# Shifted-window attention and MLP: scores transposed, softmax bound from a row sum, root sums folded to 32 rows and spread by transfers

**Profiler page.** How to read it: one execution, slowest core, us unless ns; L and a number is a source line. 1 busy time by engine, 2 the same in 40 slices (tenths; PEclk the granted TensorE clock), 3 DMA queues, 4 the chain that set the end, 5 groups by cost and what they waited for, 6 DMA issues and landing times.

```text
span 1060.1 us, 29727 instructions
## 1 busy us (share of the span) xinstructions
PE 932.7 (88%) x11164; PEld 485.8 (46%) x11164; DVE 884.3 (83%) x1771; ACT 691.8 (65%) x1009; POOL 836.5 (79%) x1033
## 2 busy tenths in 40 slices
PE   2799999999999999999999999999983988877950
PEld 2355555555555555555555555555541222222210
DVE  1699999999999999999999999999983468888775
ACT  0566766666666766666666666666642798877850
POOL 4589999899989999999989999999973046655565
PEclk9999999999999999999999999999997899999885
DMA  5212222222222222222222222222111368898875
GB/s 47 51 45 66 83 62 62 66 76 71 62 66 66 82 62 63 66 76 70 62 67 66 82 61 64 66 84 62 53 51 50 102 186 253 262 245 243 235 213 183
DMA packets 80529, 104.16 MB, mean 98 GB/s; under 512 B 33764, under 2 KB 35204, under 8 KB 80388
## 3 DMA queue, kind: packets, MB, share of 16 engines
q1 hardware_dynamic: 62420, 85.37, 28.4%
q0 software_dynamic: 17584, 16.90, 6.4%
q10 hardware_dynamic: 384, 0.00, 0.0%
HBM read 51.04 MB, written 34.28 MB: 80 GB/s over the span
## 4 chain that ended last, share of the span: by engine, by line
PE 52%; DVE 13%; issue 11%; DMA 10%; ACT 10%; POOL 2%; SPq 1%; DVEq 0%; POOLq 0%; ACTq 0%
PE bank L274 15%; DMA placed<-root_scratch 8%; PE bank L339 7%; PE bank L331 6%; PE bank L294 6%; PE bank L317 5%; PE bank L324 5%; DVE PT L407 4%; ACT r_a L394 4%; DVE smax L456 4%; ACT r_a L396 4%; PE bank L603 3%; PE bank L612 2%; DMA y<-Y 2%; PE bank L289 1%
## 5 line engine op out<-in xcount | busy, mean ns | idle before, releaser
L541 POOL TENSOR_SCALAR placed<-kn,const_sb 128x512 f32<-128x512 f32 x512 | 344.1, 697 | 21.8 <-DVE kn L498 21.7
L274 PE MATMUL bank<-placed,PT 128*32 128x144 f32 x4096 | 153.6, 291 | 22.9 <-DVE PT L407 6.0
L633 ACT ACTIVATE placed<-bank,fc_b 128x1024 f32<-128x1024 f32 x128 | 134.7, 1113 | 40.7 <-PE bank L603 40.6
L274 PEld LDWEIGHTS bank<-placed,PT 128*32 128x32 f32 x4096 | 116.9, 110 | 87.7 <-issue 60.9
L679 POOL TENSOR_TENSOR m_y<-placed,m_x 128x512 f32<-128x512 f32 x64 | 81.1, 1267 | 85.1 <-DVE placed L658 85.1
L294 PEld LDWEIGHTS bank<-placed,qm 128*32 128x32 f32 x4096 | 104.0, 109 | 80.1 <-issue 80.1
L294 PE MATMUL bank<-placed,qm 128*32 128x128 f32 x4096 | 138.4, 276 | 0.0
L555 POOL TENSOR_TENSOR x<-ln_z,xT 128x512 f32<-128x512 f32 x64 | 130.2, 2035 | 5.3
L519 POOL TENSOR_TENSOR o_sum<-OT 128x256 f32<-128x256 f32 x128 | 93.9, 733 | 45.0 <-DVE OT L439 44.9
L530 POOL TENSOR_SCALAR qm<-qn,rows_scale 128x512 f32<-128x512 f32 x128 | 89.7, 711 | 23.9 <-DVE qn L486 23.9
L603 PE MATMUL bank<-m_x,w 32*128 32x512 f32 x512 | 91.9, 684 | 16.8 <-DMA m_x<-x_scratch 10.0
(11 more groups left out here) (109 smaller groups left out, 1742.3 us busy)
## 6 DMA issues: line engine op xcount, KB each, us to landing
X<-x SPq DMA_DIRECT2D x64, 256.0 KB, 2.8
placed<-v_sb SPq DMA_DIRECT2D x512, 32.0 KB, 2.0
x_scratch<-x SPq DMA_DIRECT2D x64, 256.0 KB, 2.3
m_x<-x_scratch SPq DMA_DIRECT2D x64, 256.0 KB, 6.0
placed<-root_scratch POOLq DMA_DIRECT2D x64, 256.0 KB, 6.9
y<-Y SPq DMA_DIRECT2D x64, 256.0 KB, 5.1
root_scratch<-root SPq DMA_DIRECT2D x11, 64.0 KB
const_sb<-constants SPq DMA_DIRECT2D x1, 639.5 KB
```

The costliest lines, as they stand in the source:

```text
L274: mm = nc.tensor.matmul(bank[32 * g:32 * g + 32, 6 + n // 2, (n % 2) * VW:(n % 2 + 1) * VW], PT[:, st * 128 + g * 32:st * 128 + g * 32 + 3 ...
L541: last = nc.gpsimd.tensor_scalar(kblk[:, v % 2, :, j * N:(j + 1) * N], kn[:, v % 2, :].rearrange("p (w m) -> p w m", m=N), cst["c_mask_row ...
L633: nc.scalar.activation(hid[:, first:first + 2, :], h_pair(2 * t + p), ACT.Gelu, bias=fc1_b[:, 0:1]).then_inc(S["gelu_done"], 1)
```

**Timings so far.**

| quantity | value |
|---|---|
| median of 3 runs | 1062.13 us (1059.72 to 1062.27) |
| the profiled execution | 1061.98 us, span 1060.1 us |
| busy TensorE matmul (PE), share | 932.7 us, 88% |
| busy VectorE (DVE), share | 884.3 us, 83% |
| busy ScalarE (ACT), share | 691.8 us, 65% |
| busy GpSimd (POOL), share | 836.5 us, 79% |
| HBM read and written | 51.04 MB and 34.28 MB |

**Computes.**

```python
qkv = xw @ qkv_w.T + qkv_b                       # k has no bias
qn = q / jnp.maximum(jnp.linalg.norm(q, axis=-1, keepdims=True), 1e-12)
kn = k / jnp.maximum(jnp.linalg.norm(k, axis=-1, keepdims=True), 1e-12)
attn = jnp.einsum('whnd,whmd->whnm', qn, kn) * scale[None] + bias[None]
attn = jax.nn.softmax(attn, axis=-1)
out = jnp.einsum('whnm,whmd->whnd', attn, v) @ proj_w.T + proj_b
x = x + _layernorm(out, norm1_g, norm1_b)
h = jax.nn.gelu(x @ fc1_w.T + fc1_b, approximate=False) @ fc2_w.T + fc2_b
x = x + _layernorm(h, norm2_g, norm2_b)
```

**Change tried.**

- The keys' block is now the stationary operand of the score matmul and the masked queries' block the moving one, so that scores and exponentials come out with the key in the rows, and the value matmul takes them as they are. The transposes of the exponentials are gone.
- In place of each row's maximum a bound is used: ScalarE takes exp(score/4) in bf16, a bf16 matmul sums it over the keys, ScalarE takes Ln, and a second bf16 matmul adds -4 times that and the position bias to the scores in PSUM. ScalarE then exponentiates from PSUM.
- The three sums of squares (q, k, projection) become three matmuls with 32 output rows each, side by side in one bank. One Ln and one Exp over 96 rows give all roots, and three transfers from SBUF to SBUF copy each 32 rows to 128.
- VectorE copies q and k out of PSUM ahead of the roots; ScalarE copies the projection out. The residual add of the first norm moves from GpSimd to VectorE.
- The first norm's shift is added in the MLP stage: to the MLP's bias in the setup, and by GpSimd to the tile after the first MLP matmul has read it. The projection and first norm run at lag 4 and 5 instead of 3.

The core of the diff:

```diff
+            def row_sums_of(s, half):
+                wait(eng, "root_exp_ready", 2 * s + half + 1)
+                wait(eng, "lnrow_done", s)
+                nc.tensor.matmul(st_ps[96:128, :], row_sel[:, 32 * half:32 * half + 32], row_exp[:, half, :],
+                                 start=(half == 0), stop=(half == 1), skip_group_check=True).then_inc(S["row_ready"], 1)
+            def finish_of(s, half):
+                wait(eng, "lnrow_done", s + 1)
+                nc.tensor.matmul(s_ps[half], finish[:, cols(half)], shift[:, :], start=False, stop=True,
+                                 skip_group_check=True).then_inc(S["fin_ready"], 1)
...
-                nc.tensor.matmul(s_ps[half], query_sel[:, :], bias3[:, :], start=True, stop=False,
-                                 skip_group_check=True)
...
-                nc.tensor.matmul(st_ps, cst["c_head_ones"][:, :], sq_q[:, :], start=True, stop=True
-                                 ).then_inc(S["ssq_ready"], 1)
...
+                wait(eng, "ln_done", t)
+                if on(t, 0):
+                    wait(eng, "sqq_ready", t + 1)
+                    mm = nc.tensor.matmul(st_ps[0:32, :], cst["c_fold_head"], sq_q, start=True, stop=True,
+                                          skip_group_check=True)
+                    wait(eng, "sqk_ready", t + 1)
+                    mm = nc.tensor.matmul(st_ps[32:64, :], cst["c_fold_head"], sq_k, start=True, stop=True,
+                                          skip_group_check=True)
+                if on(t, A_LAG):
+                    wait(eng, "sqa_ready", t - A_LAG + 1)
+                    mm = nc.tensor.matmul(st_ps[64:96, :], cst["c_fold_chan"], sq_a, start=True, stop=True,
+                                          skip_group_check=True)
...
+                nc.scalar.activation(row_exp[:, half, :], s_ps[half], ACT.Exp, scale=0.25).then_inc(S["root_exp_ready"], 1)
...
+                nc.scalar.activation(shift[96:128, :], st_ps[96:128, :], ACT.Ln).then_inc(S["lnrow_done"], 1)
...
+                nc.scalar.activation(roots[rows, t % 2, :], st_ps[rows, :], ACT.Ln, scale=LN_SCALE, bias=sum_bias[rows, 0:1]
+                                     ).then_inc(S["ln_done"], 1)
...
+            spread = lambda first: roots[first:first + 32, t % 2, :].unsqueeze(1).broadcast_to([32, 4, COLS])
             if on(t, 0):
+                wait(eng, "roots_ready", t + 1)
+                wait(eng, "kn_done", t)
+                eng.dma_start(r_k, spread(32)).then_inc(S["rk_in"], 16)
+                wait(eng, "qn_done", t)
+                eng.dma_start(r_q, spread(0)).then_inc(S["rq_in"], 16)
...
-                nc.vector.transpose(PT[:, cols], P[:, cols]).then_inc(S["pt_ready"], 1)
...
-                nc.vector.tensor_reduce(smax[:, half, :], s_ps[half].rearrange("p (c m) -> p c m", m=N), AX_X, ALU.max
-                                        ).then_inc(S["max_done"], 1)
...
+                nc.vector.tensor_scalar(q_ev[:, t % 2, :], qa_ps, chan[:, BQ:BQ + 1], None, ALU.add
+                                        ).then_inc(S["qev_done"], 1)
...
+                nc.vector.tensor_copy(k_ev[:, t % 2, :], k_ps).then_inc(S["kev_done"], 1)
...
+                nc.vector.tensor_tensor(
+                    x1[:, s % 2, :].rearrange("p (i s r w) -> p i s r w", i=TILES, s=WS, r=WS), natural(ln_t),
+                    natural(xT[:, s % XT_RING, :]), ALU.add).then_inc(S["x1_ready"], 1)
...
-                nc.gpsimd.tensor_scalar(ln_z[:, :], ln_t[:, :], chan[:, G1:G1 + 1], x1_shift[:, 0:1],
-                                        ALU.mult, ALU.add).then_inc(S["z_done"], 1)
...
+                nc.gpsimd.tensor_scalar(m_x[:, s % X_RING, :], m_x[:, s % X_RING, :], ones[:, 0:1], y_shift[:, 0:1],
+                                        ALU.mult, ALU.add).then_inc(S["mx_shifted"], 1)
```

More of the change, by code:

```diff
@@ L40 @@
 VW = (BLOCKS + 1) * N
-ATTN_UNROLL = 6
+X_LEAD, LAST_LAG = 2, 5
+XT_RING = 7
+A_LAG = 4
 F_RING, X_RING = 18, 18
+WORK_SLOTS = 33
 GROUP = 6
@@ L82, in constants @@
             fold[gg * C:(gg + 1) * C, n, GROUPS * n + gg] = 1 / C
+    row_sel, finish = np.zeros((128, 2, 32), np.float32), np.zeros((128, 2, 128), np.float32)
+    for half in (0, 1):
+        row_sel[p, half, 8 * half + p // N] = row_sel[p, half, 16 + 8 * half + p // N] = 1
+        finish[96 + 8 * half + p // N, half, p] = -4
+        for n in range(3):
+            finish[32 * n + p % 32, half, p] = 1
     return {
-        "c_head_ones": same(HD),
+        "c_fold_head": (p[:, None] // HD == np.arange(32)[None] // 2).astype(np.float32),
+        "c_fold_chan": (p[:, None] // C == np.arange(32)[None] // HD).astype(np.float32) / C,
         "c_chan_mean": same(C) / C,
@@ L127, in window_block @@
         cst = {name: const_sb[0:rows, a:b] for name, (rows, a, b) in place.items()}
-        query_sel = sb("query_sel", [96, 128], BF16)
+        row_sel, finish = sb("row_sel", [128, 64], BF16), sb("finish", [128, 256], BF16)
         wq, wk, wv = (sb(n, [128, 128]) for n in ("wq", "wk", "wv"))
@@ L132, in window_block @@
         wp_nat, wp = sb("wp_nat", [128, 128]), sb("wp", [128, 128])
+        qk_cols = sb("qk_cols", [128, 2 * C])
         w1 = sb("w1", [4 * C, HIDDEN])
@@ L147, in window_block @@
         bias_q = sb("bias_q", [32, 32])
-        bias_rest = sb("bias_rest", [32, 32])
+        bias_key, bias_rest = sb("bias_key", [32, 32]), sb("bias_rest", [32, 32])
         bias_part = sb("bias_part", [32, 3, 32], BF16)
[L150 to L160, removed]
+        shift = sb("shift", [128, 512], BF16)
+        sum_bias, ln_eps, undo_bias = (sb(n, [128, 1]) for n in ("norm_bias", "ln_eps", "undo_bias"))
+        work = sb("work", [128, WORK_SLOTS * COLS])
+        def taker(region, slots):
+            free = iter(range(slots))
+            def take(n):
+                first = [next(free) for _ in range(n)][0]
+                return region[:, first * COLS:(first + n) * COLS].rearrange("p (u n) -> p u n", n=COLS)
+            return take
@@ new lines, in window_block @@
+        attn_buf = taker(work, WORK_SLOTS)
+        X, xT = attn_buf(2), attn_buf(XT_RING)
+        sq_q, sq_k, sq_a, r_q, r_k, r_a, qn, kn, o_sum, ln_t = (attn_buf(1)[:, 0, :] for _ in range(10))
+        q_ev, k_ev, a_ev = attn_buf(2), attn_buf(2), attn_buf(2)
+        P, On, OT, x1 = attn_buf(2), attn_buf(2), attn_buf(2), attn_buf(2)
+        roots = sb("roots", [96, 2, COLS])
+        row_exp = sb("row_exp", [128, 2, COLS], BF16)
+        v_sb = sb("v_sb", [64, 3, 2, 2, TILES * GROUPS, N])
@@ L166, in window_block @@
[L166 to L182, removed]
@@ L191, in window_block @@
         bank = ctx.enter_context(nc.psum_tensor("bank", [128, 8, 512], F32))
-        q_ps, k_ps, va_ps, st_ps = (bank[:, n, :] for n in range(4))
+        qa_ps, k_ps, v_ps, st_ps = (bank[:, n, :] for n in range(4))
         s_ps = [bank[:, 4, :], bank[:, 5, :]]
@@ L217, in carrier @@
             eng.sem_inc(S["pool_passed"], 1)
-        def schedule(eng, step, unroll, depth):
-            for t in range(STEPS + depth):
-                step(t // unroll, t % unroll)
         def on(t, lag):
[L226 to L245, removed]
-            if on(t, 0):
-                u = v % 2
-                wait(eng, "pv_ready", 2 * (t - 1))
-                wait(eng, "v_copied", t + 1)
+            return 0 <= t - lag < STEPS
@@ new lines, in attn_pe, with values_of @@
+        def attn_pe(eng, t):
+            cols = lambda i: slice(i * 128, (i + 1) * 128)
+            def row_sums_of(s, half):
[7 more added lines that the diff above has]
+                                 skip_group_check=True).then_inc(S["fin_ready"], 1)
+            def values_of(s, half):
+                wait(eng, "p_ready", 2 * s + half + 1)
+                wait(eng, f"v_in{s % 2}", BLOCKS * 16 * (s // 2 + 1))
+                wait(eng, "on_ready", 2 * s + half)
@@ L299, in attn_pe @@
+            if t == 3:
+                wait(eng, "bias_ready", 1)
             if on(t, 0):
                 wait(eng, "xT_ready", t + 1)
-                wait(eng, "qn_done", t)
-                nc.tensor.matmul(q_ps, wq[:, :], xt, start=True, stop=True).then_inc(S["q_ready"], 1)
-                wait(eng, "kn_done", t)
+                wait(eng, "aev_done", t - A_LAG)
+                nc.tensor.matmul(qa_ps, wq[:, :], xt, start=True, stop=True).then_inc(S["q_ready"], 1)
+            if on(t, 3):
+                row_sums_of(t - 3, 0)
@@ L305, in attn_pe @@
+            if on(t, 0):
+                wait(eng, "kev_done", t)
                 nc.tensor.matmul(k_ps, wk[:, :], xt, start=True, stop=True).then_inc(S["k_ready"], 1)
-                wait(eng, "ln1_done", t - 3)
+            if on(t, 3):
+                row_sums_of(t - 3, 1)
+            if on(t, 0):
+                wait(eng, "v_copied", t)
                 for i in range(TILES):
-                    mm = nc.tensor.matmul(va_ps[:, cols(i)], xt[:, cols(i)], wv[:, :], start=True, stop=True)
```

(115 more changed lines are left out.)

346 lines of the change are left out of this document (128 added, 218 removed).

**Predicted.** Matmul was taken to bound the attention step, at 10.5 us with the third sum's delay; 64 steps saving 1.39 us each gave 1062 - 89 + 10 (fill and drain) = 983 us, range 950 to 1025.

**After the run.** The edit saved 0.99% of the run time.

The changed kernel takes 1053.28 us (median of 9 runs, 1045.81 to 1061.83) against 1062.13 us before (median of 9, 1059.72 to 1065.14). The ratio is 0.9901, with a 95% interval of 0.9873 to 0.9929: about 1% faster, where 7.4% was forecast. The ratio is taken over executions in the chip's fast state, which leaves out the one of 1061.83 us, so it is not quite the quotient of the two medians (0.9917). The profiled execution took 1051.43 us, its span 1049.8 us.

The account below looks back on a forecast made before the run.

Parts of the forecast that it names:

- Matmul sets the pace, with a step of 10.5 us: Attention stage: matmul still bounds the step, 10.0 us of work, with the third sum about 0.5 us late, giving 10.5 us.
- The sum: Whole kernel: 1062 us, less 89 us over 64 attention steps, plus 10 us of fill and drain, gives 983 us.
- strongest way to be slower: SyncE's queue, attention: roots land after VectorE wants them, a loop of latencies; at 12.1 us, 1085 us; chance of slower 0.07.
- The rival: Attention stage: late roots make the period a loop of latencies; at 12.1 us the kernel takes 1085 us; slower 0.07.
- Matmul falls from 11.65 to 10.0 us a step: Attention stage: sums of squares placed side by side save about 2.1 us; two more bf16 matmuls cost 0.44 us.
- VectorE falls from 10.9 to 9.0 us a step: Attention stage: maxima, subtractions and transposes go, 4.1 us; two PSUM copies and the residual add cost about 2.2 us.
- GpSimd falls to 8.2 us: Attention stage: from 10.95 us a step, GpSimd loses an add of 2.04 us and a scaling of 0.77 us.
- ScalarE stays near 8.3 us, and the third sum comes 0.5 us late: Attention stage: a serial ScalarE path of finish, two exponentials, projection copy and its square delays the third sum 0.5 us.
- Fill and drain 10 us longer: Attention stage's ends: projection and norm run one to two steps later, lengthening fill and drain by about 10 us.
- The MLP stage keeps its time: MLP stage: GpSimd gains 0.7 us of work per step, where it is half idle, and the time stays.

**Why the prediction was wrong.**

The main cause of the measured outcome is a ring of waits that the change itself makes. On SyncE's queue it puts the store of the normed tile, which waits for VectorE's residual add late in VectorE's step, ahead of the transfers that bring the roots of q and k to VectorE; VectorE needs those before it can reach its next residual add. The attention stage's step, 11.80 us before, took 11.34 us in the changed kernel. With that store alone put behind the value transfers, and nothing else touched, the kernel took 1016.26 us instead of 1053.28, and the step fell to 10.82 us. With one more transfer put into the ring it took 1080.22 us. With 0.3 us of matmul's work taken out of each step while the ring stood, it took 1045.53 us, and its ratio to the kernel before (0.9886) cannot be told from the changed kernel's (0.9901).

Point by point:

- *Matmul sets the pace, with a step of 10.5 us.* This is the step that failed. The sum had no term for the path through the roots' transfers. The prediction named that path as its strongest way to be slower, knew that the store waits for VectorE, and gave a slower ending 0.07, but the 12.1 us that it put on the path came without terms, and nothing of it went into the sum. In the changed kernel, from its chain between 200 and 700 us and per step, the path is: residual add 1.41, store 0.35, issue of k's roots 0.67, landing of q's roots 4.88, q's product 0.76, half 0 of the values 1.13, norm product 1.02, and 1.1 us of gaps, in all 11.3 us. At the prices of the profile before the same path comes to only about 8.2 us, an estimate: an add of 0.7, a store's issue of 0.58, another issue of 0.6, a landing of 2.8 us as for the load of the same 256 KB, a product of 0.7, 2.1 for half 0 of the values with its transpose and the gaps, and a norm product of 0.75. So adding it up at those prices would not have shown the ring above 10.5 us either. The 3 us between the two are the landing (4.88 for 2.8), the add (1.41 for 0.7) and the norm product (1.02 for 0.75). Why the landing was so much longer was not tried; the mean busy share of the DMA engines rose from 0.25 to 0.57. The rival's own figure was wrong too: it put the ring at 12.1 us and 1085 us, and it turned at 11.34 us, below the 11.80 us of before, so the kernel came out 1% faster and not slower.
- *Matmul falls from 11.65 to 10.0 us a step.* In the changed kernel it was busy 183.57 / 200 x 11.34 = 10.4 us, with the store moved 195.66 / 200 x 10.82 = 10.6 us, and with the two row sums side by side as well 186.02 / 200 x 10.80 = 10.05 us. So the sum comes out for one order of the matmuls and is short by 0.5 us for the one in the change. Part of it is the price of a bf16 matmul that stands alone. The prediction took 0.22 us from the chain of waits, but in the timeline of before the next matmul started 0.31 us after it. With the store moved, a lone row sum holds 0.32 us of the chain:

```profile
502.99 1.06 PE bank L312 x2
504.04 0.32 PE bank L269
504.36 1.05 PE bank L317 x2
505.42 0.32 PE bank L269
```

  From the start of q's matmul (L312) to that of the values' (L323) it is 2.75 us here, and 2.45 us with the row sums side by side. Whether it is the passage between fp32 and bf16 that costs was not separated: q's fp32 matmul, behind fp32 ones, held as much (1.06 us) as k's behind a bf16 one.
- *VectorE falls from 10.9 to 9.0 us a step.* The mechanism was right, the size was not: 172.91 / 200 x 11.34 = 9.8 us. The residual add takes 1.40 us where 0.7 was assumed, and the norm product 1.02 us where it took 0.75 us before.
- *GpSimd falls to 8.2 us.* It was 166.64 / 200 x 11.34 = 9.4 us. Its placing of a 128x512 block, the same instruction in both kernels, took at most 711 ns before and up to 1473 ns after (min/median/max in ns, by source line; before, then after):

```profile
L541 POOL TENSOR_SCALAR placed<-kn,const_sb x512: 691/697/711, 38.4 to 787.1; 128x512 f32<-128x512 f32 x171
```

```profile
L532 POOL TENSOR_SCALAR placed<-work,const_sb x512: 684/692/1473, 47.5 to 768.5; 128x512 f32<-128x512 f32 x171
```

  Before, VectorE's products with the roots read one operand from PSUM. The change copies q, k and the projection out of PSUM first and gives VectorE the residual add, so four more of VectorE's instructions a step now read both operands from SBUF. Over the kernel the placing alone grew from 344.1 to 416.9 us of busy time, 1.1 us a step. The changed kernel's trace has the same instructions with and without the other engine beside them:

| instruction | beside the other engine | otherwise |
|---|---|---|
| VectorE's norm product, both operands in SBUF | 1.02 us (at 496.8 us) | 0.75 us (last two drain steps, GpSimd idle) |
| VectorE's residual add, both in SBUF | 1.40 us (497.8 us) | 1.02 us (last two drain steps) |
| VectorE's transposition, one operand | 0.71 us (496.1 us) | 0.71 us (780.9 us, GpSimd idle) |
| VectorE's scaling of the values, one operand in PSUM | 0.42 us (median, 400 to 600 us) | 0.42 us (780 us) |
| GpSimd's placing of q | 1.12 and 1.46 us (started at 497.2 and 498.3 us, beside the norm product and the add) | 0.69 us (495.9 us, beside VectorE's scaling of the values and transposition) |
| GpSimd's add of the heads | 1.09 us (777.6 us, beside the norm product) | 0.73 us (781.8 us) |

  It is not always both engines that take longer: at 505.55 us VectorE's product of q with its roots kept its 0.69 us, and GpSimd's scaling of k, started at 505.6 us, took 1.21 us where the one ahead of it had taken 0.69 us. Why they lengthen each other is not shown, and no run here isolates it; with the residual add cut to 8 columns, on the kernel with the store moved and the row sums side by side, the longest placing was 1123 ns.
- *ScalarE stays near 8.3 us, and the third sum comes 0.5 us late.* ScalarE was busy 134.81 / 200 x 11.34 = 7.6 us. The weight load of the third sum waited for ScalarE's square by about 0.4 us a step (3.7 us over 9 steps, at most 0.5), as forecast, but this wait is not in the chain that set the step.
- *Fill and drain 10 us longer.* They were 17.0 us longer (0.6 and 16.4). The projection runs one step later and the norm two, and the norm needs a transfer of roots, which took 3.5 us in the last drain step. The granted clock also fell further: between 790 us and 809 us it was 0.52, where the kernel before had 0.66 between 800 and 821 us. Matmul was busy 3.96 of those 19 us, and 10.06 of the 15 us ahead of them; before it was busy 7.95 of the 21 us, and 9.22 of the 15 us ahead. In the changed kernel the projection's matmul held the chain for 2.09 us at 792.11 us, at a granted clock of 0.50, and for 1.13 us at 782.56 us, at 1.00. How much of the 16.4 us is lag and how much is clock was not tried.
- *The MLP stage keeps its time.* It did, within 1.4 us; GpSimd, half idle there before (busy 122.57 of 239 us), was busy 184.18 of 240 us.

Against the forecast of 983 us, 70 us are missing. The ring's part of the 63 steps is (11.34 - 10.82) x 63 = 33 us. A step that stays at 10.82 us with the ring gone, not 10.5, is 20 us. A step before of 11.80 us on average, and not the 11.89 us read from one pair, is 6 us, and 64 steps counted for 63 is 1 us. Fill, drain and MLP are 8 us, and 2 us lie between the medians and the profiled executions.

What holds the step at 10.8 us once the store is moved is not one thing. Matmul alone was shown not to be it (0.5 us less of its work changed nothing), and ScalarE's order neither: with the Ln of the row sums put ahead of q's square, the wait for it was replaced by one for GpSimd. Leaving out VectorE's residual add took the step to 10.60 us, but it shortened GpSimd's placing as well, so which of these two was in the way is not shown. In the stretch looked at there, SyncE's issuing of thirteen transfers was the whole chain, at 10.50 us a step. How far the step would go with all of these relieved stays open.

**What to carry to other kernels.**

A transfer that feeds the next step must not stand, in its queue, behind one that waits for the end of this step (here such a store, moved, gave 37 us back). Before trusting the sum of the bound engine, close each ring across queue, transfer and engine, with the landing time of the transfer in it, and lay its length beside the forecast step. Leave room for its terms to grow: here the nearest row of the kernel before was a load of the same size that landed in 2.8 us, and q's roots took 4.9 us in a kernel that moves twice the bytes in this stage (139 against 69 GB/s). When one engine is 98% busy, its work is still not proved to be the only limit: take half a microsecond from it and see. Copying VectorE's operands from PSUM to SBUF went here with longer instructions on both VectorE (its norm product 1.02 us, 0.75 us before) and GpSimd (its longest placing 1.47 us, 0.71 us before), so price both from a stretch where the other one works.

**What the runs showed that was not expected.**

- Reordering three issues on one queue, with the same transfers and the same bytes, made the kernel 27 us slower, and moving one store on that queue made it 37 us faster.
- Of the three 256 KB transfers of roots the first two took 0.61 us each to issue and the third 1.10 us (medians). With the order changed, the third was another one and took 1.22 us. In single steps the long issue fell on one of the first two.
- With the store moved, two bf16 matmuls set side by side instead of apart took about 0.5 us a step from matmul's busy time, more than the 0.29 us worked out from the chain.
